# A two-layer recurrent and mixture-of-experts kernel: the second layer's head steps get one order per engine, and four products move into the gate banks

## The diff under test

`HEAD1` stays for the first pair's head, with other slots. For the other three heads each engine gets a table of its own (`PE1`, `ACT1`, `DVE1`, `POOL1`), most users a slot or more behind their makers. The two convolution products (`xi0`, `xi1`, split in halves) and the two z products enter the ring of the two gate banks, ahead of the gates of experts 3 to 6; ACT evicts them at the head of that expert's four gates. The norm of the next pair begins at slot 1 in place of 6, its input is loaded a pair earlier, and the end of the pair before moves one slot: the second sum of y to slot 3, tanh and the output product to 4, g to 5.

```diff
 C1 = J1 * N
+Y_BANK, OUT_BANK, HID_BANK, DRIVE_BANK, UP_BANK, DX_BANK, HEAD_BANK = 0, 1, 2, 4, 5, 6, 7
 RING = 4
...
          25: "less ln"}
-HEAD1 = {6: "stat1", 7: "var1", 9: "xn", 11: "xnT", 12: "logits", 13: "lmax", 14: "xi0 lexp",
-         16: "xs0 z0 sz0", 17: "row0", 18: "xi1 soft1", 20: "xs1 z1 sz1", 21: "row1 soft2", 22: "dt0 soft3",
-         23: "rest0", 25: "dt1 less0 rest1", 26: "cwT less1", 29: "ln hand xr", 30: "low del0", 31: "dec0"}
+HEAD1 = {6: "stat1", 7: "var1", 9: "xn", 11: "xnT", 12: "logits", 13: "lmax", 14: "lexp xi0 xs0",
+         16: "row0", 17: "soft1 xi1 xs1", 19: "soft2", 20: "soft3", 21: "cwT", 22: "dt0", 23: "z0 sz0 rest0",
+         24: "row1 less0", 25: "z1 sz1", 26: "dt1", 27: "rest1", 28: "less1", 29: "ln xr", 30: "del0", 31: "dec0"}
+
+
+EXTRA = {3: "xi0", 4: "xi1", 5: "z0", 6: "z1"}
+PE1 = {6: "xnT", 8: "logits", 9: "xi0a", 10: "xi0b", 13: "row0 xi1a", 14: "xi1b", 15: "cwT", 17: "dt0", 18: "z0",
+       21: "row1", 22: "z1", 23: "dt1"}
+ACT1 = {5: "xn", 7: "xnT", 10: "lexp", 14: "row0", 17: "cwT", 19: "dt0", 22: "row1", 25: "dt1", 27: "ln", 29: "hand xr",
+        30: "dec0"}
+DVE1 = {1: "stat1", 2: "var1", 4: "xn", 9: "lmax", 11: "soft1", 12: "soft2", 13: "soft3", 21: "rest0", 26: "rest1",
+        29: "del0", 30: "low"}
+POOL1 = {2: "var1", 21: "less0", 27: "less1"}
 XW_SLOT = 30

 CHUNKS0 = [int(1.4 * c) for c in range(N)]
...
+FINISH_Y0 = CHUNKS1[N - 1] + SUM_LAG1 + 1

 TAIL0 = {27: "y", 28: "yn1", 29: "yn2", 30: "yn", 31: "ynT s"}
...

+STREAM = [item for e in range(E) for item in ([EXTRA[e]] if e in EXTRA else []) + list(range(FT * e, FT * e + FT))]
+assert len(STREAM) % HIDS == 0
+
+
+def stream_bank(item):
+
+    return HID_BANK + STREAM.index(item) % HIDS
+
+
+def stream_before(item, extras):
+
+    items = [k for k in STREAM if extras or isinstance(k, int)]
+    at, bank = STREAM.index(item), stream_bank(item)
+    earlier = [k for k in items if stream_bank(k) == bank and STREAM.index(k) < at]
+    return earlier[-1] if earlier else None
+
...

+        def extra_bank(j, name):
+
+            return bank[HEAD_BANK if first_pair(j) else stream_bank(name)][:, :]
+
         def first_pair(j):
...
                 last = i == PAIRS - 1
-                if not last:
-                    load_x(i + 1, 1)
                 if i == 0:
...
                 for u in range(UNITS):
+                    if u == LATE + 1 and i + 2 < PAIRS:
+                        load_x(i + 2, 1)
                     if u == LATE:
                         send_out(i - 1 if i else PAIRS - 1, int(i > 0))
                         if i == PAIRS - 1:
                             sp.wait_ge(x_out.sem, x_out.at0(PAIRS, 0))
                         load_residual(i, 1)
...
-                    for name in now(HEAD1, u):
-                        head(name, j)
+                if i + 1 < PAIRS:
+                    for name in now(DVE1, u):
+                        head1(name, i + 1)

             def late1(i, u):
                 if u < 2:
                     finish_hidden(i, UNITS - 2 + u)
-                if u == 2:
+                if u == 3:
                     finish_y(i, 1)

-                if u == 4:
+                if u == 5:
                     dve.wait_ge(tg_ready.sem, tg_ready.at1(i, 1))
                     v.scalar_tensor_tensor(out=g[:, :, :], in0=tg[:, :, :], scalar=1.0, in1=tiles(bank[HEAD_BANK][:, :]),
...
                     act.wait_ge(dx_ready.sem, dx_ready.at1(j, 0 if m == 1 or first_pair(j) else -1))
-                    a.activation(xs[:, m, :], hb[:, :], ACT.Silu, bias=col1("bconv", m)).then_inc(head_read.sem, 1)
+                    a.activation(xs[:, m, :], extra_bank(j, f"xi{m}"), ACT.Silu, bias=col1("bconv", m)).then_inc(head_read.sem, 1)
                 if name == "xr":
...
                 act.wait_ge(hid_ready.sem, hid_ready.at1(i, freed(u, i)))
-                a.activation(sg[:, PLACE[u], :], bank[HID_BANK + u % HIDS][:, :], ACT.Silu).then_inc(silu_ready.sem, 1)
+                a.activation(sg[:, PLACE[u], :], bank[stream_bank(u)][:, :], ACT.Silu).then_inc(silu_ready.sem, 1)

             def slot1(i, u, head=None, j=None, late=None):
+                e = u // FT
                 if u == 0 and late is first_late:
                     hand_over1(i)
                     split_high(2 * E - 1)
                 if u == 0 and late:
                     late(u)
-                steps_ = now(HEAD1, u) if head else []
                 if u % FT == 0:
-                    silu(i, u)
-                    silu(i, u + 1)
-                    for name in steps_:
-                        if name in ("xs0", "xs1"):
-                            head(name, j)
-                    silu(i, u + 2)
-                    silu(i, u + 3)
-                    for name in steps_:
-                        if name in ("sz0", "sz1"):
-                            head(name, j)
-                    for c in DECAYS1[u // FT]:
+                    if e in EXTRA and i + 1 < PAIRS:
+                        head1({"x": "xs", "z": "sz"}[EXTRA[e][0]] + EXTRA[e][-1], i + 1)
+                    for f in range(FT):
+                        silu(i, u + f)
+                    if u > 0 and late:
+                        late(u)
+                    for c in DECAYS1[e]:
                         form_decay(i, c)
-                if u > 0 and late:
+                elif late:
                     late(u)
                 if u == LATE:
                     keep(i)
-                for name in steps_:
-                    if name not in ("xs0", "xs1", "sz0", "sz1"):
-                        head(name, j)
...

             def late1(i, u):
                 if u == 2:
                     act.wait_ge(down_done.sem, down_done.at1(i, UNITS))
                     a.activation(yfT[:, :], bank[OUT_BANK][:, :], ACT.Copy).then_inc(yfT_ready.sem, 1)
-                if u == 3:
+                if u == 4:
...

+            def head_free(j, name):
+
+                at = BANK1.index(name)
+                if not first_pair(j):
+                    at = max([BANK1.index(k) + 1 for k in BANK1[:at] if k not in EXTRA.values()], default=0)
+                pe.wait_ge(head_read.sem, head_read.at1(j, at))
+
+            def extra_free(j, name):
+
+                if first_pair(j):
+                    head_free(j, name)
+                    return
+                before = stream_before(name, True)
+                pe.wait_ge(silu_ready.sem, silu_ready.at1(j - 1, before + 1))
+
+            def project(j, name, taps):
+
+                m = int(name[2])
+                dst = extra_bank(j, name[:3])
+                for k in taps:
+                    w_k = w_cv[:, k, :] if k < KC - 1 else w_in1[:, 0:J1 * 128]
+                    ins = t.matmul(by_batch(dst), w_k[:, 128 * m:128 * m + 128], XNP[:, :, k:k + L], start=(k == 0), stop=(k == KC - 1))
+                if KC - 1 in taps:
+                    ins.then_inc(head_ps.sem, 1)
+
             def head1(name, j):
-                if name not in BANK1:
+                item = name[:3] if name[:2] == "xi" else name
+                if item not in BANK1:
                     return
...
+                if name in ("xi0", "xi1", "xi0a", "xi1a", "z0", "z1"):
+                    extra_free(j, item)
+                elif item not in EXTRA.values():
+                    head_free(j, name)
                 if name == "xnT":
                     pe.wait_ge(g_ready.sem, g_ready.at1(j, -1))
                     pe.wait_ge(xn_ready.sem, xn_ready.at1(j, 1))
                     transposes(hb, lambda k: xn[:, k, :], head_ps)
+                if name in ("xi0", "xi0a"):
+                    pe.wait_ge(*use1(head_read, j, "xnT"))
+                    if first_pair(j):
+                        pe.wait_ge(cv_ready.sem, cv_ready.at0(0, 1))
                 if name in ("xi0", "xi1"):
-                    m = int(name[-1])
-                    if m == 0:
-                        pe.wait_ge(cv_ready.sem, cv_ready.at0(0, 1))
-                    for k in range(KC):
-                        taps = w_cv[:, k, :] if k < KC - 1 else w_in1[:, 0:J1 * 128]
-                        last = t.matmul(by_batch(hb[:, :]), taps[:, 128 * m:128 * m + 128], XNP[:, :, k:k + L], start=(k == 0), stop=(k == KC - 1))
-                    last.then_inc(head_ps.sem, 1)
+                    project(j, name, range(KC))
+                if name in ("xi0a", "xi1a"):
+                    project(j, name, range(KC // 2))
+                if name in ("xi0b", "xi1b"):
+                    project(j, name, range(KC // 2, KC))
                 if name in ("z0", "z1"):
                     m = J1 + int(name[-1])
-                    head_product(128, w_in1[:, 128 * m:128 * m + 128], XNT)
+                    t.matmul(by_batch(extra_bank(j, name)), w_in1[:, 128 * m:128 * m + 128], XNT, start=True, stop=True).then_inc(head_ps.sem, 1)
                 if name == "logits":
                     for k in range(2 * TT):
```

(71 more changed lines are left out.)

## The program it belongs to

```python
# second layer: recurrence on 256 channels, 16 states each
x, z = jnp.split(hidden @ in_proj_w.T, 2, axis=-1)
xc = conv_b
for k in range(4):                        # causal convolution over tokens
    xc = xc + xp[:, k:k + L, :] * w[:, k]
x = silu(xc)
dt_r, Bm, Cm = jnp.split(x_dbl, ...)      # x_dbl: a product of x, per head
delta = softplus(dt_r @ dtw + dt_proj_b)
s = s * exp(delta * A) + (delta * x) * B_t          # scan over the tokens
y = sum_n(s * C_t) + x * Dskip
s_out = (y * silu(z)) @ out_proj_w.T

# second layer: all eight experts, 512 hidden units each, on every token
h = silu(xn @ w_gate[e]) * (xn @ w_up[e])
cw = softmax(xn @ w_router) * softmax(xn @ w_gating / 0.1)    # normalised
g = silu(sum_e(cw[e] * (h @ w_down[e])))
x = x + s_out * g
```

## Where the time went without the edit

| | before |
|---|---|
| median of 3 runs | 908.33 us (901.88 to 913.71) |
| profiled execution: its own time / span | 906.77 us / 904.7 us |
| PE busy | 738.9 us (82%) |
| PE weight loads busy | 392.1 us (43%) |
| DVE busy | 631.9 us (70%) |
| ACT busy | 506.3 us (56%) |
| POOL busy | 527.0 us (58%) |
| DMA moved | 137.86 MB, mean 152 GB/s |
| granted PE clock, mean | 0.943 |

### Profiler output for the unedited kernel

The page is one execution under the profiler, slowest core; times in us unless marked ns, Lnnn a source line. Parts: engine busy times, 40 slices in busy tenths (PEclk is TensorE's granted clock), DMA queues, the critical chain, the costliest instruction groups (busy, mean ns, idle before and its releaser), DMA issues. The chain is left out here.

```text
span 904.7 us, 8892 instructions
## 1 busy us (share of the span) xinstructions
PE 738.9 (82%) x2160; PEld 392.1 (43%) x2160; DVE 631.9 (70%) x1013; ACT 506.3 (56%) x755; POOL 527.0 (58%) x420
## 2 busy tenths in 40 slices
PE   2747987899789967868799769898778896888996
PEld 1324554455445543434444335453344442344443
DVE  4399559936984765357776578766669676778884
ACT  2734544455446535676646557557557456656661
POOL 0086526534661563208856658866659765659894
PEclk9988988998899989989999999999889999999999
DMA  9275465443734583267735467747456655648881
GB/s 269 74 214 153 124 221 144 137 140 98 181 97 132 153 227 90 76 155 185 200 106 150 123 161 182 190 124 175 119 146 179 183 143 124 152 125 214 203 192 34
DMA packets 90515, 137.86 MB, mean 152 GB/s; under 512 B 7896, under 2 KB 29088, under 8 KB 90464
## 3 DMA queue, kind: packets, MB, share of 16 engines
q1 hardware_dynamic: 90464, 137.30, 57.1%
HBM read 133.73 MB, written 3.54 MB: 152 GB/s over the span
## 5 line engine op out<-in xcount | busy, mean ns | idle before, releaser
L659 DVE TENSOR_TENSOR_SCAN state<-decay,bank 128x512 f32<-128x512 f32 x192 | 233.7, 1217 | 11.7 <-ACT decay L1204 1.0
L1413 PE MATMUL bank<-XH,wh 128*128 128x512 f32 x256 | 170.9, 667 | 26.7 <-ACT sg L1253 12.8
L1529 PE MATMUL bank<-xw,wu 128*128 128x512 f32 x256 | 141.5, 635 | 57.1 <-DVE hid L775 56.8
L923 POOL TENSOR_TENSOR product<-state,CB 128x512 f32<-128x512 f32 x96 | 122.4, 1275 | 86.4 <-DVE state L659 84.6
L1217 ACT ACTIVATE hid<-bank,early 128x512 f32<-128x512 f32 x128 | 86.9, 684 | 132.7 <-PE bank L1470 124.5
L652 DVE TENSOR_TENSOR bank<-bank,CB 128x512 f32<-128x512 f32 x192 | 133.5, 695 | 27.9 <-DMA CB<-crow 20.7
L1470 PE MATMUL bank<-hid,wd 128*128 128x512 f32 x256 | 143.6, 644 | 0.0
L1204 ACT ACTIVATE decay<-delta,negA 128x510 f32<-128x510 f32 x192 | 126.9, 710 | 10.0 <-DVE delta L639 7.3
L1538 PE MATMUL bank<-hid,wd 128*128 128x512 f32 x256 | 132.2, 599 | 0.0
L925 POOL TENSOR_TENSOR product<-product 128x512 f32<-128x512 f32 x96 | 123.6, 1288 | 7.5
L1253 ACT ACTIVATE sg<-bank 128x512 f32<-128x512 f32 x128 | 74.3, 597 | 89.2 <-PE bank L1415 81.0
(11 more groups left out here) (166 smaller groups left out, 922.3 us busy)
## 6 DMA issues: line engine op xcount, KB each, us to landing
CB<-crow SPq DMA_DIRECT2D x256, 256.0 KB, 5.1
CB<-crow SPq DMA_DIRECT2D x64, 512.0 KB, 5.4
cwb<-cwrow SPq DMA_DIRECT2D x64, 256.0 KB, 5.6
wu<-W_dram SPq DMA_DIRECT2D x8, 256.0 KB, 5.9
wd<-W_dram SPq DMA_DIRECT2D x8, 256.0 KB, 5.9
wu<-Wu_dram SPq DMA_DIRECT2D x8, 256.0 KB, 5.6
xw<-Wg_dram SPq DMA_DIRECT2D x8, 256.0 KB, 4.1
wd<-Wd_dram SPq DMA_DIRECT2D x8, 256.0 KB, 4.3
```

Of the source, the lines that this page charges most:

```text
L659: v.tensor_tensor_scan(state[:, c % RING, :], decay[:, PLACE[c], :], drive, 0.0, ALU.mult, ALU.add).then_inc(state_ready.sem, 1)
L923: p.tensor_tensor(addend, state[:, c % RING, :], cs, ALU.mult).then_inc(state_used.sem, 1)
L1413: t.matmul(dst, wh[:, e, ws], XH[:, :], start=True, stop=False)
L1529: t.matmul(bank[UP_BANK][:, :], wu[:, e, 128 * f:128 * f + 128], xw[:, e % 2, :], start=True, stop=True).then_inc(up_ps.sem, 1)
```

## On the chip

Run time went down by 3.7%.

| | before | after |
|---|---|---|
| median of 4 runs each, beside one another | 905.98 us | 872.91 us |
| range | 901.88 to 913.71 | 870.76 to 876.97 |
| ratio, 95% interval | | 0.9631 [0.9553, 0.9708] |
| profiled execution: own time / span | 906.77 / 904.7 us | 870.76 / 868.7 us |

A forecast was written before the change was run, and what follows sets the result against it. PE and DVE were taken to bound the second layer together. Gains of 22.5 us (softplus) and 9.4 (pair's end) less 7.2 (ring) made 24.7 us, 883.6 us; predicted 884 us, between 862 and 908.

The forecast's parts named there:

- The step that DVE's stand holds PE: Second layer: PE and DVE serve each other every slot, so either's wait on a third engine holds both; no separate size.
- The recovery around the softplus: Step-size and softplus stretches of three headed pairs: PE's shortfall against 38.55 us of 40 is recovered, 22.5 us.
- The end of the pair: Y sums' reader, tanh and g one slot back: half of DVE's 12.0 and 6.8 us waits gained, 9.4 us.
- the last pair would hardly move: Last pair, which carries no second-layer head: hardly any change in its time.
- the cost of the ring: Gate banks: twelve extra tenants each make the next gate product wait about 0.60 us for an eviction, 7.2 us lost.
- The sum: Whole kernel: 22.5 + 9.4 - 7.2 = 24.7 us less, 883.6 us.
- The way to the other side: Gate banks: tenants' evictions wait up to 4.3 us, twelve times 52 us, giving 928 us; slower by over 2%: 0.14.

The follow-up runs named there:

- a version without this wait: The changed kernel without ACT's small exponential (866.88 us), with the second convolution and first z product exchanged in the gate banks' ring: 873.75 us.

## Afterwards

### Why the prediction was right, and where its sum was off

The main cause is that DVE no longer stands for operands whose makers had not had time to finish. With only two of the change's shifts put into the kernel before, the rounding steps of the softplus two slots later and the end of each pair one slot later, it took 876.6 us, against 909.9 for before and 873.8 for the whole change on the same chip: 33.3 of its 36.1 us. In one profile of each, the second layer alone went from 482.5 to 458.3 us with the two shifts and to 451.0 with the whole change, so there 24.2 of 31.5 us are theirs: most of the gain, but not nearly all of it. The waits of before name both places: from 480 to 890 us DVE stood 20.6 us for the softplus operand and 12.0 and 6.8 us for the y sums and for tanh. The earlier norm and the earlier load of the next input were not run alone.

- The step that DVE's stand holds PE, because the two serve each other every slot, held. PE's idle time in a pair with a head fell from 19.1 and 19.9 us to 10.0 and 9.4, with its busy time nearly unchanged.
- The recovery around the softplus was put at 22.5 us, for three moves at once: the rounding later, z out of the head bank, the head earlier. The rounding steps moved alone gave 16.7 us, and 6.3 us in each middle pair, close to the 6.9 us that DVE had stood for that operand there. The ring of the gate banks, which takes z and the convolutions out of the head bank, gave another 5 to 7 us, so together the size was near. Its reading is not borne out: it took the busy share of PE's fullest 40 us as what the step-size stretches would reach. With the rounding alone moved, the stretches at the same times held 32.1, 32.2 and 34.2 us of 40, not 38.6. After the whole change such stretches do hold 38, but with other work moved into them. That the size came near all the same is partly luck.
- The end of the pair was put at 9.4 us, half of its waits. Alone it gave 12.8 us; taken out of the changed kernel it cost 9. That the last pair would hardly move was wrong: it went from 97.8 to 94.4 us, since its first slots carry the third pair's end. With this shift alone it took 94.9 us, with the rounding alone moved 99.6.
- The step that failed is the cost of the ring: twelve extra tenants of the gate banks at one eviction of 0.60 us each, 7.2 us on the slow side. With the same orders and one head bank the kernel took 880.8 us, 29.5 less than before in place of 36.1. So the ring took 5 to 7 us off. Its evictions show only as 3.4 us more of waiting by the gates' weight loads over two pairs, and PE's gate products waited 4.4 us with and without it: in the timeline PE has a down and an up product to do while z is evicted. In the one bank a convolution waited for its neighbours' evictions, up to 1.5 us each.
- The sum, 24.7 us, fell short of the measured 33 to 36 mainly because these 7.2 us should not have been taken off; the end of the pair, 3.4 us above its term, is most of the rest.
- The way to the other side did occur in part: in each of three heads ACT stood 4.3 us until DVE had used the tile that the second convolution overwrites. PE was still at that convolution, and a version without this wait was no faster (117.8 against 117.4 us per pair).

### What to carry to other kernels

Where engines run fixed in-order streams, look for an engine that stands for an operand made in its own slot, and move the user a slot later: here two such moves gave most of 36 us (33 by the medians, 24.2 of 31.5 in the traces of the second layer) without any work removed. A wait counts only if the engine that bounds the stretch stands with it, so check a forecast cost against what that engine still has queued. After such a change read the seams again: one needless table load per pair at the seam was worth another 7 us in the changed kernel; with the two shifts alone no gain showed in the medians.

### What was not expected of the hardware

The clock of PE differs between executions of one kernel, and in the main the time goes with it. Of eleven runs of the kernel before on one chip, that with a mean granted clock of 0.930 took 914.73 us and that with 0.944 took 904.64 (1.0 is 2.4 GHz, the lower level is 1.2). The pair length from one profile repeated within 0.3 us in the two kernels that were profiled twice, while the end of layer one moved from 416.4 to 407.4 us in one of them and from 408.5 to 413.4 in the other, so a few microseconds of a local change are better read from such a stretch than from a whole time.
